# Softmax attention: q and k as scaled f16 pairs, two heads side by side in TensorE's rows

## What was changed

Each of q and k is scaled by a power of two per expert and tile of 128 features, found from its largest value, and split into two f16 parts, high and rest; the new `stage_qkv_pairs` does this, and finds the largest value over the partitions with a GpSimd all-reduce. The product of the two powers is handed to Exp as its scale. Three products of parts are kept, so a head needs 48 rows (50 with the maxima) in place of 96 (98), and two heads are put at rows 0 and 64 of q and k. A job is now a pair of heads, a tile and half of the columns: two matmuls of 374 or 375 columns, one for each head, in row ranges of their own and with results in two PSUM banks, and one maximum and one Exp over both. There are still 24 jobs a unit. Maxima of both halves are combined by a minimum of their negatives. The 48 columns of their f16 parts go through a TensorE matmul with the identity, into 128 free columns of a key job's buffer, from which ScalarE copies them; 4 transfers a unit bring them to q's rows instead of 8. Sums and outputs leave by one store of 128 rows in place of 8, and the second unit of the first attention is loaded at the start of the stage. The loads of a unit's q and k are still 12, of half the size. The last attention, with top 16, is unchanged.

```diff
+Q_PAIR = (0, 0, 1)
+K_PAIR = (0, 1, 0)
+PAIR_STACK = HD * len(Q_PAIR)
...
+def stage_qkv_pairs(nc, name, src, w_qkv, cols, v_bias, q_pair, k_pair, v_aug, exp_scale, experts, heads, scale):
...
+            def put_parts(e, m):
+                sp.wait_ge(lo_done, QK * e + m + 1)
+                dst = q_pair if m < MC else k_pair
+                u = G * e + 2 * (m % MC)
+                for half in range(2):
+                    sp.dma_start(dst[u + half].rearrange("s r t -> r s t"),
+                                 part[half * QUAD * HD:(half + 1) * QUAD * HD, m]).then_inc(part_stored[m], 16)
...
+        @block.gpsimd
+        def _(pool):
+            for e in range(experts):
+                pool.wait_ge(peak_done, QK * (e + 1))
+                nc.gpsimd.partition_all_reduce(most[:, e], peak[:, e], P, bass.bass_isa.ReduceOp.max).then_inc(most_done, 1)
+
+        @block.scalar
+        def _(act):
+            def high(e, m):
+                if m == 0:
+                    act.wait_ge(scale_step, SCALE_STEPS * (e + 1))
+                if e:
+                    act.wait_ge(part_stored[m], 32 * e)
+                nc.scalar.activation(part[:, m, 0], whole[:, e % 2, m], ACT.Copy, scale=inv[:, e, m:m + 1]).then_inc(hi_done, 1)
+
+            for e in range(experts):
+                act.wait_ge(cols_done, e + 1)
+                for m in range(QK):
...
+                    act.wait_ge(qk_mm, QK * e + m + 1)
+                    if e >= 2 and m == 0:
+                        act.wait_ge(lo_done, QK * (e - 1))
+                    nc.scalar.activation(whole[:, e % 2, m], qk_ps[m % 2][:, 0:T], ACT.Identity, bias=col_sb[:, e, m:m + 1],
+                                         scale=scale if m < MC else 1.0).then_inc(whole_done, 1)
+                    if e:
+                        high(e - 1, m)
+            for m in range(QK):
+                high(experts - 1, m)
...
+            def largest(e, m):
+                dve.wait_ge(whole_done, QK * e + m + 1)
+                nc.vector.tensor_reduce(peak[:, e, m:m + 1], whole[:, e % 2, m], AX, ALU.max, apply_absolute_value=True
+                                        ).then_inc(peak_done, 1)
+
+            def scales(e):
+                base = SCALE_STEPS * e
+                dve.wait_ge(most_done, e + 1)
+                nc.vector.tensor_scalar(own[:, e], most[:, e], 2.0 ** -60, 2.0 ** 60, ALU.max, ALU.min).then_inc(scale_step, 1)
+                dve.wait_ge(scale_step, base + 1)
+                bits = own[:, e].bitcast(mybir.dt.uint32)
+                nc.vector.tensor_scalar(bits, bits, 0x7f800000, None, ALU.bitwise_and).then_inc(scale_step, 1)
+                dve.wait_ge(scale_step, base + 2)
+                nc.vector.reciprocal(inv[:, e], own[:, e]).then_inc(scale_step, 1)
+                nc.vector.tensor_tensor(exp_scale[:, MC * e:MC * (e + 1)], own[:, e, 0:MC], own[:, e, MC:QK], ALU.mult
+                                        ).then_inc(scale_step, 1)
+                dve.wait_ge(scale_step, base + 3)
+
+            def low(e, m):
+                dve.wait_ge(hi_done, QK * e + m + 1)
+                nc.vector.scalar_tensor_tensor(part[:, m, 1], whole[:, e % 2, m], inv[:, e, m:m + 1], part[:, m, 0],
+                                               ALU.mult, ALU.subtract).then_inc(lo_done, 1)
...
-def stage_softmax_attention(nc, name, q_parts, k_parts, v_aug, o_out, sum_out, units):
+def stage_softmax_attention(nc, name, q_pair, k_pair, v_aug, exp_scale, o_and_sums, ident, units):
...
-        ROWS = STACK + MAX_PARTS
         AHEAD = min(UNITS_AHEAD, units)
-        q_sb = sb("q", [ROWS, AHEAD, QUAD, TP], BF16)
-        k_sb = sb("k", [ROWS, AHEAD, QUAD, T], BF16)
+        PAIRS = QUAD // 2
+        HALF_ROWS = P // 2
+        q_sb = sb("q", [P, AHEAD, PAIRS, TP], F16)
+        k_sb = sb("k", [P, AHEAD, PAIRS, T], F16)
         v_sb = sb("v", [P, AHEAD, TILES, P])
         probT = sb("probT", [P, 3, QUAD, T])
-        negmax = sb("negmax", [P, QUAD * TILES])
-        max_parts = sb("max_parts", [P, MAX_PARTS, 32], BF16)
-        max_rows = sb("max_rows", [P, MAX_PARTS, 32], BF16)
+        negmax = sb("negmax", [P, 2, QUAD * TILES])
+        own_max = sb("own_max", [P, QUAD * TILES])
+        max_parts = sb("max_parts", [P, 2, MAX_PARTS, QUAD // 2 * TILES], F16)
+        max_rows = sb("max_rows", [2 * MAX_PARTS * (QUAD // 2) * TILES, P], F16)
+        ident_sb = sb("ident", [P, P])
+        ident_16 = sb("ident_16", [P, P], F16)
+        ones = sb("ones", [MAX_PARTS, PAIRS, T], F16)
         u_sb = sb("u", [P, 2, T])
 
         ring = [ctx.enter_context(nc.psum_tensor(f"{name}_ring{k}", [P, 2 * BANK], F32)) for k in range(3)]
         u_ps = ctx.enter_context(nc.psum_tensor(f"{name}_u_ps", [P, 2 * BANK], F32))
 
         N = QUAD * TILES
-        LEAD = N + 6
+        LEAD = N + 10
+        FIRST = max(AHEAD - 1, 2)
+        ROWS_AT = (N - 1 - LEAD) % N + 2
+        SPARE = BANK - P
+        MAX_ROWS = 2 * MAX_PARTS * (N // 2)
...
         def put_unit(sp, k, u):
-            for parts, src, dst in ((Q_PARTS, q_parts, q_sb), (K_PARTS, k_parts, k_sb)):
+            for parts, src, dst in ((Q_PAIR, q_pair, q_sb), (K_PAIR, k_pair, k_sb)):
                 for slot, part in enumerate(parts):
-                    sp.dma_start(dst[slot * HD:(slot + 1) * HD, k, :, 0:T],
-                                 src[u:u + 1, part].rearrange("o (h r) t -> r (o h) t", r=HD)
-                                 ).then_inc(loaded[k], 16)
+                    by_half = src[u:u + 1, part].rearrange("o (p f r) t -> f r (o p) t", f=2, r=HD)
+                    for f in range(2):
+                        at = HALF_ROWS * f + slot * HD
+                        sp.dma_start(dst[at:at + HD, k, :, 0:T], by_half[f]).then_inc(loaded[k], 16)
             sp.dma_start(v_sb[:, k, 0:TILES - 1], v_aug[u:u + 1, 0:(TILES - 1) * P].rearrange("o (c p) n -> p (o c) n", p=P)
                          ).then_inc(loaded[k], 16)
             sp.dma_start(v_sb[0:K_SIZE[-1], k, TILES - 1], v_aug[u:u + 1, (TILES - 1) * P:T].rearrange("o p n -> (o p) n")
                          ).then_inc(loaded[k], 16)
-        LOADS = 16 * (2 * len(Q_PARTS) + 2)
+        LOADS = 16 * (4 * len(Q_PAIR) + 2)
 
         def put_sums(sp, k, u):
-            for h in range(QUAD):
-                for row, out in ((HROWS * h, o_out), (HROWS * h + HD, sum_out)):
-                    sp.dma_start(out[u:u + 1, h * HD:(h + 1) * HD].rearrange("o r t -> (o r) t"),
-                                 u_sb[row:row + HD, k]).then_inc(stored[k], 16)
-        STORES = 16 * 2 * QUAD
+            sp.dma_start(o_and_sums[u], u_sb[:, k]).then_inc(stored[k], 16)
+        STORES = 16
 
         def put_rows(sp, k):
-            for block32 in range(4):
+            for f in range(2):
                 for part in range(MAX_PARTS):
-                    sp.dma_start(q_sb[STACK + part:STACK + part + 1, k].rearrange("p h (t x) -> p (h t) x", t=TILES)
-                                 [:, :, 32 * block32:32 * block32 + 32],
-                                 max_rows[32 * block32:32 * block32 + N, part]).then_inc(rows_loaded, 16)
-        ROW_LOADS = 16 * 4 * MAX_PARTS
+                    at = HALF_ROWS * f + PAIR_STACK + part
+                    row = (MAX_PARTS * f + part) * (N // 2)
+                    sp.dma_start(q_sb[at:at + 1, k].rearrange("o p (t x) -> o (p t) x", t=TILES),
+                                 max_rows[row:row + N // 2]).then_inc(rows_loaded, 16)
+        ROW_LOADS = 16 * MAX_PARTS * 2
+
+        def job_of(n):
+            pair, rest = divmod(n, 2 * TILES)
+            return (pair, *divmod(rest, 2))
+
+        def key_job_of(n):
+            c, rest = divmod(n, QUAD)
+            return (c, *divmod(rest, 2))
+
+        both = lambda ps, rows, half: ps[0:rows].rearrange("p (f x) -> p f x", f=2)[:, :, 0:HALVES[half][1] - HALVES[half][0]]
 
...
-            for k in range(AHEAD - 1):
+            put_unit(sp, 0, 0)
+            sp.dma_start(ident_sb[:], ident).then_inc(ident_loaded, 16)
+            for k in range(1, FIRST):
                 put_unit(sp, k, k)
+            sp.wait_ge(ones_done, 1)
+            for k in range(AHEAD):
+                for f in range(2):
+                    at = HALF_ROWS * f + PAIR_STACK
+                    sp.dma_start(k_sb[at:at + MAX_PARTS, k], ones[:]).then_inc(ones_loaded, 16)
...
+            def logits(k, n, where):
+                pair, t, half = job_of(n)
+                lo, hi = HALVES[half]
+                for f in range(2):
+                    a, b = HALF_ROWS * f, HALF_ROWS * f + PAIR_STACK
+                    mm = nc.tensor.matmul(where[0:K_SIZE[t], BANK * f:BANK * f + hi - lo],
+                                          q_sb[a:b, k, pair, P * t:P * t + K_SIZE[t]], k_sb[a:b, k, pair, lo:hi],
+                                          start=True, stop=True)
+                return mm
+
+            def turn(u, where):
+                pe.wait_ge(part_done, 3 * u + 3)
```

(131 more changed lines are left out.)

122 lines of the change are left out of this document (117 added, 5 removed).

## What the kernel has to compute

```python
# first attention: D = 128, 8 heads of 16 (the sort by buckets is undone again)
dots = jnp.einsum('bhid,bhjd->bhij', sq, sk) / math.sqrt(hd)
attn = jax.nn.softmax(dots, axis=-1)
out = jnp.einsum('bhij,bhjd->bhid', attn, sv)
...
# each of 4 experts: D = 256, 16 heads of 16
attn = jax.nn.softmax(jnp.einsum('bhqd,bhkd->bhqk', q, k) * SCALE, axis=-1)
o = jnp.einsum('bhqk,bhkd->bhqd', attn, v).transpose(0, 2, 1, 3).reshape(h.shape)
```

## Baseline

| what | value |
|---|---|
| time, median of 3 runs (lowest, highest) | 4420.9 us (4305.14, 4467.02) |
| profiled execution, its own time | 4325.1 us |
| its span, slowest core | 4323.3 us |
| PE, DVE, ACT, POOL busy, whole span | 89%, 80%, 38%, 39% |
| 600 to 700 us: PE, DVE, ACT busy; granted clock | 99.3, 80.7, 65.3 us; 1.00 |
| 700 to 800 us: the same | 98.3, 74.3, 59.7 us; 0.91 |
| PE busy in atte: query logits, key logits, probabilities by v | 203.9, 200.4, 208.9 us |
| DVE maxima, ACT Exp in atte | 355.7 us (935 ns each), 305.6 us (796 ns each) |
| atte: first load issued, first matmul, first key logits, last key logits | 443.7, 461.9, 491.6, 975.1 us |
| att: first load issued, first matmul | 75.4, 89.2 us |
| atte: loads of q and k | 192 of 93.6 KB |
| LSTM, two matmul lines | 1831.5 and 1830.4 us |

### One profiled run, no edit

One profiled execution on the slowest core, in us unless ns is written; L12 is line 12 of the kernel. 1 busy time (PEld: TensorE's weight loads), 2 busy tenths in 40 slices (PEclk: granted clock), 3 DMA queues, 4 the chain that ended last, 5 costly groups with the idle time before them and its releaser, 6 DMA issues. The chain is left out here.

```text
span 4323.3 us, 249829 instructions; the slowest of 8 cores (4290.4 to 4323.3 us)
## 1 busy us (share of the span) xinstructions
PE 3858.3 (89%) x103768; PEld 3183.9 (74%) x103768; DVE 3471.3 (80%) x19186; ACT 1661.9 (38%) x7046; POOL 1699.9 (39%) x9046
## 2 busy tenths in 40 slices
PE   3556699996989999999999999999999999989634
PEld 1134233336989999999999999999999999985313
DVE  3344678754449999999999999999999999984337
ACT  1332356564743333333333333333333333333215
POOL 0000000000026666666666666666666666651003
PEclk6778699997899999999999999999999999999866
DMA  2117434316420000000000000000000000011020
GB/s 56 35 53 202 77 56 73 55 30 229 165 78 8 8 15 8 8 12 12 8 8 15 8 8 12 12 8 8 15 8 8 11 13 8 7 31 49 28 61 12
DMA packets 146191, 164.40 MB, mean 38 GB/s; under 512 B 22026, under 2 KB 131730, under 8 KB 144786
## 3 DMA queue, kind: packets, MB, share of 16 engines
q1 hardware_dynamic: 144658, 152.37, 14.0%
q0 software_dynamic: 1152, 8.39, 0.5%
HBM read 103.05 MB, written 57.43 MB: 37 GB/s over the span
## 5 line engine op out<-in xcount | busy, mean ns | idle before, releaser
L2065 PE MATMUL lstm_z_ps<-lstm_w_mv,lstm_h_st 128*32 128x256 f16 x47936 | 1831.5, 273 | 8.5 <-POOL lstm_h_st L2097 8.5
L2056 PE MATMUL lstm_z_ps<-lstm_w_mv,lstm_h_st 128*32 128x256 f16 x47936 | 1830.4, 273 | 6.0 <-DVE lstm_gates L2130 6.0
L2135 DVE STREAM_TRANSPOSE lstm_zt<-lstm_z_ps 128x256 f32<-128x256 f32 x2996 | 1348.6, 450 | 38.9 <-PE lstm_z_ps L2065 14.2
L2065 PEld LDWEIGHTS lstm_z_ps<-lstm_w_mv,lstm_h_st 128*32 128x32 f16 x47936 | 1276.2, 97 | 50.9 <-POOL lstm_h_st L2097 25.5
L2121 ACT ACTIVATE lstm_gates<-lstm_z 128x16 f32<-128x16 f32 x2996 | 647.7, 216 | 1713.2 <-DVE lstm_z L2142 1713.2
L2056 PEld LDWEIGHTS lstm_z_ps<-lstm_w_mv,lstm_h_st 128*32 128x32 f16 x47936 | 1223.8, 96 | 92.8 <-DVE lstm_gates L2130 6.3
L2097 POOL TENSOR_TENSOR lstm_h_st<-lstm_hist,lstm_h_st 128x4 f16<-128x4 f32 x2992 | 655.9, 219 | 604.2 <-DVE lstm_prod L2149 603.8
L2092 POOL TENSOR_TENSOR lstm_hist<-lstm_o_scaled,lstm_tc 128x4 f32<-128x4 f32 x2996 | 607.9, 203 | 410.0 <-issue 7.9
L2142 DVE TENSOR_REDUCE lstm_z<-lstm_zt 128x16 f32<-128x48 f32 x2996 | 646.9, 216 | 0.2
L2086 POOL COPY lstm_zt<-lstm_xw 128x16 f32<-128x16 f32 x2996 | 594.9, 199 | 117.9 <-DMA lstm_xw<-scratch_xw 117.7
L2125 ACT ACTIVATE lstm_tc<-lstm_gates 128x4 f32<-128x4 f32 x2996 | 564.7, 188 | 0.3 <-DVE lstm_gates L2153 0.3
(11 more groups left out here) (228 smaller groups left out, 2317.4 us busy)
## 6 DMA issues: line engine op xcount, KB each, us to landing
lstm_xw<-scratch_xw SPq DMA_DIRECT2D x60, 384.0 KB, 3.8
scratch_xw<-xw_x SPq DMA_DIRECT2D x24, 748.0 KB, 3.4
atte_q<-scratch_atte_q SPq DMA_DIRECT2D x96, 93.6 KB
atte_k<-scratch_atte_k SPq DMA_DIRECT2D x96, 93.6 KB
xw_raw<-in_wh POOLq DMA_DIRECT2D x8, 1024.0 KB, 9.8
scratch_xw<-xw_x SPq DMA_DIRECT2D x8, 752.0 KB, 5.8
scratch_atte_v<-attep_v SPq DMA_DIRECT2D x20, 256.0 KB, 4.8
atte_v<-scratch_atte_v SPq DMA_DIRECT2D x16, 320.0 KB
```

The lines of the kernel that those rows point to most:

```text
L2056: mm = nc.tensor.matmul(z_ps[g][32 * tile:32 * tile + 32, 0:GATE_COLS * 32], hi_alone(g, s, k), w_mv[:, d, own.start + s, k, tile, 1], sta ...
L2065: mm = nc.tensor.matmul(z_ps[g][32 * tile:32 * tile + 32, 0:GATE_COLS * 32], lo_then_hi(g, s, k), w_mv[:, d, own.start + s, k, tile, 0], s ...
L2135: nc.vector.transpose(zt[:, g, j % 2, :, 0:PARTS_IN * SLOT], z_ps[g][:, 0:GATE_COLS * 32]).then_inc(turned[g], 1)
```

## Expected

TensorE bounds the expert attention before, VectorE after; -63 (expert units), -4 and -20 (first attention), -20 (loads, transfers, stores) and +12 (new split) give -95 us from 4305 to 4325, so 4220 us, range 4150 to 4330.

## Measured

Faster: a run takes 2.9% less time than it did.

The kernel takes 0.9707 of the time before, 95% interval 0.9665 to 0.9749. The profiled execution took 4181.3 us, the fastest of before 4305.1 us. (The medians, 4293.0 us against 4365.6 us over 4 runs each, mix in executions in which cores of the chip ran with a lower granted clock; these are left out of the ratio.)

What follows compares the result with a forecast made beforehand.

Steps and rivals of the forecast that it cites:

- the mechanism of the gain: Expert attention: two heads in separate row ranges stream together, as four heads of the products with v already do in separate columns.
- the last unit of each attention: The last unit has no query logits and was to stay at ScalarE's pace, with no gain counted for it.
- each logits step: Expert attention: key logits (0.33 us) and query logits (0.41) each fall to about 0.2, TensorE to some 0.87 us a job.
- VectorE as the new limit: Expert attention after the change: VectorE sets the pace, 0.94 us a maximum plus 0.03 us of gap.
- 26 us a unit: Expert attention: about 26 us a unit with two copies and three small operations, against 30.2 before.
- this loop: Expert attention: Exp, next query logits, products, next key logits come to about the same time as VectorE's 0.94 plus 0.03 us.
- 15 units of 4.2 us, -63: Expert attention: 15 of 16 units each save 4.2 us, -63 us in all.
- -20 us for the second unit's load: First attention: most of the 23.13 us wait for the second unit's load goes, -20 us.
- -4 us for the jobs: First attention: one unit gains from the faster jobs, -4 us.
- +12 us: End of both projection stages: the new split waits for the all-reduce, then does high and low passes of 0.80 to 0.94 us each.
- -20 us for loads, row transfers and stores: Both stages: loads of half the size, fewer row transfers and a single store, -20 us.
- half the clock for a less busy TensorE: Attention stages: job terms double to some 1.7 us, 16 units lose about 190 us, near 4480 us; slower by over 2%: 0.06.

## Review

### Why the prediction was nearly right in size, and wrong in what sets the pace

Forecast was 4220 us, 95 us less than before; the kernel lies at 0.9707 of before, some 127 us less (4301.7 to 4174.9 us, median of the cores' spans). The direction and the mechanism of the gain held, several terms were off, and two steps were wrong: what sets the pace afterwards, and that the last unit of each attention would stay as it was.

**Main cause.** The gain comes mostly from two heads' matmuls streaming together in separate row ranges. With both matmuls of a pair on all 128 rows, so that they can't overlap, and the rest of the change kept, a job went back from 1.035 to 1.20 us and the experts' key phase (first to last matmul of the logits by key) from 397.8 to 465.4 us, against 467.8 before the change; the kernel stood at 0.990 of before (0.9883 to 0.9917) in place of 0.9707. Part of that is the clock at the start of the phase: in the twelve middle of the 16 units (a unit is four heads, 24 jobs), 47.3 of the 49.1 us gained were lost again. Without the overlap some 43 us of the gain are left over the whole kernel; 17 of them are the early load and 9 the LSTM (both below), the others were not separated. The forecast that each logits step would fall to about 0.2 us and TensorE to 0.87 us a job was met by 0.17 us for the key logits, 0.26 for the query logits and 0.45 for the products, 0.88 in all. The Trainium skill ("TensorE: Matmul & The Clock Gate", Part 3, packing small matmuls) says that matmuls in different row groups run at the same time, and the traces agree: 0.17 us from the start of the key logits' pair to that of the query logits' with separate ranges, 0.33 us without.

**What sets the pace: the first wrong step.** The prediction had VectorE as the new limit, at 0.94 us for a maximum plus 0.03 us of gap, and added two copies and three small operations to reach 26 us a unit. With maxima over half the columns, 549 ns in place of 939, the key phase moved only from 397.8 to 395.1 us and a middle unit from 25.31 to 25.00 us, and VectorE idled instead. What sets the pace is a loop over two jobs: Exp 0.89, hand-off to the query logits 0.05, these 0.26, products 0.46, key logits until the next Exp can start 0.41, in sum 2.07 us, or 1.035 us a job. It exists because the next query logits wait for the Exp that frees their buffer, and TensorE takes its work in order. Making Exp 0.09 us shorter made two jobs 0.09 us shorter. The prediction named this loop and put it at about the same 0.97; it is the longer of the two, and so copies and small operations of VectorE cost little: a middle unit took 25.3 us, not 26, of which 24 jobs are 24.84. The forecast's own 26 doesn't follow from its terms: 24 jobs of 0.97 us are 23.3, and two copies of 0.54 us and three small operations of 0.18 us bring them to 24.9. So the pace of a job was put too low and the rest too high, and the errors cancelled in part. The 30.2 us before was likewise a mean over stretches at half clock and the last unit; a middle unit took 29.1. The term "15 units of 4.2 us, -63" measured -63.5 (442.0 to 378.5 us, or 29.5 to 25.2 us a unit): that it fits so closely is luck, since both of its levels were some 0.8 us a unit too high.

**The last unit: the second wrong step.** The prediction had it stay at ScalarE's pace. Before, it went at TensorE's, 0.88 us a job even at full clock (core 0; the columns are start, duration, engine, line, operation):

```profile
950.25 0.49 PE L1634 MATMUL atte_ring<-atte_q,atte_k 98*128 98x512 bf16 x2
...
951.13 0.49 PE L1634 MATMUL atte_ring<-atte_q,atte_k 98*128 98x512 bf16 x2
...
952.01 0.49 PE L1634 MATMUL atte_ring<-atte_q,atte_k 98*128 98x512 bf16 x2
```

Only after the change do Exps follow each other without a break, 0.84 us apart on average. In the experts' attention the last unit went from 24.9 to 19.2 us and in the first attention from 24.6 to 19.2 us, where the forecast had nothing. With the pairs on 128 rows it took 21.3 us in both, so the overlap is worth some 2 us of it. The rest was not separated; the clock is a candidate, as 0.81 was granted in the first attention's last unit before and 1.00 after.

**A price that was missed.** Exp grew from 796 to 887 ns since it takes its scale from a column; with the constant 1.0 in its place it took 795 ns, and 11.4 us of the key phase went. The Trainium skill ("ScalarE: Activation LUTs", the section on what ACT_TABLE_LOAD costs) gives about 93 ns for each such column operand; the 91 to 92 ns here agree.

**The first attention.** Forecast -20 us for the second unit's load and -4 us for the jobs; measured -18.3 and -9.2 us. With the second unit loaded at the start of the stage and nothing else changed, the kernel before took 0.996 of its time (0.9936 to 0.9984), some 17 us less. That part was sized nearly rightly. The jobs gained more since the last unit counts too: the first unit went from 29.0 to 25.8 us, the second from 24.6 to 19.2.

**The projection stages.** These are the stages that make q and k. Forecast was +12 us, for the all-reduce and for high and low passes behind it. From first load to the attention stage's first load the first one took 29.0 us before and 26.2 us after, the experts' 121.3 and 119.6 us. The all-reduce took 0.37 us and the high and low passes 0.92 and 0.99 us each; yet the stages became shorter. Smaller stores and passes taken off VectorE could have paid for the added work; this wasn't tested. With the forecast -20 us for loads, row transfers and stores, the two terms were to give -8 us. The stretches that hold them (start to the first attention's first query logits, its last key logits to the experts' first query logits, these to the first key logits) gave -3.3, -14.4 and +0.9 us, in sum -16.8, twice the forecast.

**What no term held.** The LSTM, whose code the diff leaves alone, took 2619.3 us in place of 2628.1 us, and so within 0.4 us in each of five kernels built on the new program; in the old program with the early load it took 2628.3 us. Where these 9 us come from was not tried. Part of the 6 us ahead of it is no effect: the kernel before with the early load alone has 247.1 us there, before 255.1, after 249.0.

**The other side.** The risk that was named, half the clock for a less busy TensorE, didn't come: the granted clock was 1.00 in each stretch of 25 us from 475 to 850 us. But it is close by. With the two heads' matmuls in one range of 50 rows the clock stayed at 0.50 for all of an 806 us phase and the kernel took 4645 us. The Trainium skill ("TensorE: Matmul & The Clock Gate", Part 1) has activity release the throttle; here PE was busy for 50.00 of 50 us and it was not released, while the same instructions on 128 rows had 1.00 between 700 and 750 us.

### What to carry to other kernels

Where a matmul uses half the rows or fewer, put a second one into the other half, with its result in another bank: here a pair took 0.17 us, half of the 0.33 us of the two in turn, and the granted clock came up to 1.00, as it did not with 50 rows in use. When the limit of a ring of buffers is lifted on one engine, don't take the next busiest engine as the new limit; add up the loop of hand-offs through the buffers, here Exp, the matmuls queued ahead of the next key logits and their latency, and divide by the jobs it spans. Work of an engine outside that loop is nearly free until it fills its gap (halving the maximum gave 0.3 us of 25.3 a unit), and an operand inside it is not: a column in place of a constant cost 0.09 us in every two jobs.

### What the runs showed of the hardware that was not expected

- In these runs the granted clock differed with the rows in use, while PE was busy in all of them. Same matmuls in number, columns and order: 0.50 with rows 0 to 49 (PE busy 50.00 of 50 us), 0.86 from 500 to 550 us and 1.00 from 700 to 750 us with 128 rows (the added ones zero). With one pair of two in a single row range it was 0.50 too.
- At 0.50 a job of the kernel with both heads in one range of 50 rows took 2.14 us; the kernel before, in a stretch of its trace where the clock was down (0.50 from 556 to 561 us), took 2.15 us for its job (556.18 to 558.33).
- An Exp of 750 columns took 795 ns with a constant scale and 887 ns with a column.
- A stage that a change doesn't touch moved by 9 us of 2628, the same in every kernel of the new program.
